# A fused attention and expert layer: order of division and spreads, weight loads by one expert, and one queue for the last read

### Which function is being tuned?

```python
q, k, v = split(x @ w_qkv.T)                      # heads of 8
attn = softmax(where(0 <= i - j < 64, q @ k.T / sqrt(8), -inf))
x = layernorm(x + (attn @ v) @ w_out.T + b_out)
topv, topi = top_k(x @ gate_w + gate_b, 2)
probs = softmax(topv)
for e in range(8):
    z = (x @ w1[e] + b1[e]) * (x @ w2[e] + b2[e])     # 128 -> 256
    y = silu(z @ wg[e] + bg[e]) @ w3[e] + b3[e]       # 256 -> 256 -> 128
    out += sum(probs * (topi == e)) * y
x = layernorm(x + out)
```

### What does the change do?

In even steps from -2 to 12 VectorE's division of the values of t-2 and its splitting of the keys move ahead of the two spreads of the maxima of t+1; in the other steps the division moves ahead of them too. PE and ScalarE make the keys earlier in the same step. SP loads one expert's weights (four DMAs) in each odd step from 1 to 13 and in step 2, where it loaded two experts' in each even step of the loop. At the end SP issues all four reads, where SP issued quarters 0 and 2 and ScalarE quarters 1 and 3.

```diff
@@ SP, slot
-                if s is None and t[1] % 2 == 0:
+                if s == 2 or t[1] % 2 and has(s, 1, STEPS - 3):
 
-                    e = t[0] * 4 + (t[1] - 4)
+                    e = E - 1 if s == 2 else t[0] * 2 + (t[1] - 1) // 2
                     for c, w in enumerate((w1, w2)):
-                        eng.dma_start(w_up[:, bass.ds(e, 2), c, :],
-                                      w[bass.ds(e, 2)].rearrange("e h f -> h e f")).then_inc(experts_loaded, 16)
+                        eng.dma_start(w_up[:, bass.ds(e, 1), c, :],
+                                      w[bass.ds(e, 1)].rearrange("e h f -> h e f")).then_inc(experts_loaded, 16)
...
@@ SP, end
-            for q in (0, 2):
+            for q in range(4):
                 load_two(eng, q)
@@ ACT, slot
                 if has(s, 0, STEPS - 1):
                     exps(t, 0)
+                if t[1] % 2 == 0 and has(s, -2, STEPS - 4):
+                    keys(unit_at(t, 2))
                 if has(s, 3, STEPS + 2):
                     x1_T(later(t, -3))
                 if odd:
                     tokens_T(unit_at(t, 3))
-                if t[1] % 2 == 0 and has(s, -2, STEPS - 4):
-                    keys(unit_at(t, 2))
@@ ACT, end
-            eng.wait_ge(all_sent, 1)
-            for q in (1, 3):
-                load_two(eng, q)
@@ DVE, slot
-                if find:
-                    spread_top(top_t, 0, 0)
-                    spread_top(top_t, 0, 1)
                 if adds:
                     denominators(res_t)
                     divide(res_t)
                 if t[1] % 2 == 0 and has(s, -2, STEPS - 4):
                     split_keys(unit_at(t, 2))
+                if find:
+                    spread_top(top_t, 0, 0)
+                    spread_top(top_t, 0, 1)
```

More of the change, by code:

```diff
@@ L485, in slot @@
                     eng.dma_start(routed[SPARE:SPARE + P, :], pad[:, :]).then_inc(spare_written, 16)
-                if s is None and t[1] % 2 == 0:
-                    e = t[0] * 4 + (t[1] - 4)
+                if s == 2 or t[1] % 2 and has(s, 1, STEPS - 3):
+                    e = E - 1 if s == 2 else t[0] * 2 + (t[1] - 1) // 2
                     for c, w in enumerate((w1, w2)):
-                        eng.dma_start(w_up[:, bass.ds(e, 2), c, :],
-                                      w[bass.ds(e, 2)].rearrange("e h f -> h e f")).then_inc(experts_loaded, 16)
+                        eng.dma_start(w_up[:, bass.ds(e, 1), c, :],
+                                      w[bass.ds(e, 1)].rearrange("e h f -> h e f")).then_inc(experts_loaded, 16)
                     for held, w in ((w_gate, wg), (w_down, w3)):
-                        eng.dma_start(held[:, bass.ds(e, 2), :, :].rearrange("p e c n -> p (e c) n"),
-                                      w[bass.ds(e, 2)].rearrange("e (c p) n -> p (e c) n", p=P)).then_inc(experts_loaded, 16)
+                        eng.dma_start(held[:, bass.ds(e, 1), :, :].rearrange("p e c n -> p (e c) n"),
+                                      w[bass.ds(e, 1)].rearrange("e (c p) n -> p (e c) n", p=P)).then_inc(experts_loaded, 16)
                 if has(s, 4, STEPS - 1):
@@ L739, in _ @@
             eng.wait_ge(early_chain, EARLY_LINKS)
-            eng.wait_ge(experts_loaded, 16 * (2 * E + 4))
+            eng.wait_ge(experts_loaded, 16 * (4 * E + 4))
             run_end(piece, tile_slot)
```

### What does the profiler show before the change?

The page is one execution under the profiler, slowest core; times in us unless marked ns, Lnnn a source line. Parts: engine busy times, 40 slices in busy tenths (PEclk is TensorE's granted clock), DMA queues, the critical chain, the costliest instruction groups (busy, mean ns, idle before and its releaser), DMA issues.

```text
span 310.6 us, 7631 instructions
## 1 busy us (share of the span) xinstructions
PE 241.7 (78%) x1791; PEld 176.3 (57%) x1791; DVE 215.9 (70%) x714; ACT 154.1 (50%) x410; POOL 160.7 (52%) x290
## 2 busy tenths in 40 slices
PE   2479699999799969697597878699999999995000
PEld 1158486767577757485355555566766766764000
DVE  6489678898588867856646677677777867774091
ACT  3548678686587866335125633244444334332043
POOL 6647025676646674747643652223464554656151
PEclk9999999999799998979669999999999999999555
DMA  4664562776949475864320112211111111100522
GB/s 122 198 155 129 154 177 87 202 227 185 268 123 283 144 216 181 228 222 155 110 63 1 40 50 68 77 37 52 44 46 41 51 31 52 48 18 7 203 102 102
DMA packets 30756, 36.50 MB, mean 118 GB/s; under 512 B 4716, under 2 KB 25838, under 8 KB 30592
## 3 DMA queue, kind: packets, MB, share of 16 engines
q1 hardware_dynamic: 27632, 29.69, 33.7%
q0 software_dynamic: 2336, 4.37, 4.3%
q10 hardware_dynamic: 752, 2.03, 2.0%
HBM read 25.48 MB, written 11.05 MB: 118 GB/s over the span
## 4 chain that ended last, share of the span: by engine, by line
PE 48%; DVE 13%; issue 12%; DMA 11%; SPq 5%; POOL 5%; ACT 3%; ACTq 1%; DVEq 1%; POOLq 0%
PE bank L1582 9%; PE bank L1554 8%; PE bank L1545 6%; DMA k_stack<-k_scratch 3%; PE bank L1416 3%; PE bank L1397 3%; PE bank L1401 3%; PE bank L1577 2%; DVE shift L968 2%; PE bank L1570 2%; DMA expert_out<-probs,tile_x 2%; DVE top L958 2%; DMA routed<-rows,place 2%; SPq L409 2%; DMA w_up<-expert_out 2%
## 5 line engine op out<-in xcount | busy, mean ns | idle before, releaser
L717 POOL DMA_INDIRECT expert_out<-probs,tile_x x39 | 40.3, 1035 | 58.3 <-DVE probs L1276 56.3
L817 ACT ACTIVATE probs<-bank 128x512 f32<-128x512 f32 x64 | 34.9, 592 | 20.9 <-PE bank L1401 20.6
L666 POOL DMA_INDIRECT routed<-rows,place x32 | 33.2, 1039 | 21.8 <-issue 16.9
L1582 PE MATMUL bank<-w_up,x_unit 128*128 x78 | 41.9, 620 | 0.0
L1554 PE MATMUL bank<-w_gate,x_all 128*128 x156 | 40.4, 382 | 0.5 <-DVE v_aug L1267 0.5
L1281 DVE TENSOR_TENSOR w_rows<-bank,b_up 128x512 f32<-128x512 f32 x39 | 26.9, 689 | 18.4 <-PE bank L1582 18.3
L1545 PEld LDWEIGHTS bank<-w_down,xT 128*128 128x128 f32 x156 | 20.4, 190 | 31.1 <-issue 31.1
L892 ACT COPY x_unit<-bank 128x128 f32<-128x128 f32 x39 | 10.3, 265 | 55.4 <-PE bank L1562 55.4
L968 DVE TENSOR_TENSOR shift<-top,delta_block 64x256 fp32r<-64x256 f32 x64 | 29.1, 455 | 11.5 <-PE bank L1401 9.0
L1397 PE MATMUL bank<-q_stack,k_stack 128*128 128x256 f32 x128 | 28.3, 304 | 10.5 <-issue 8.1
L958 DVE TENSOR_REDUCE top<-bank 128x4 f32<-128x384 f32 x64 | 33.5, 549 | 2.0 <-PE bank L1380 1.2
(11 more groups left out here) (177 smaller groups left out, 531.2 us busy)
## 6 DMA issues: line engine op xcount, KB each, us to landing
k_stack<-k_scratch SPq DMA_DIRECT2D x28, 160.0 KB
q_stack<-q_scratch SPq DMA_DIRECT2D x62, 64.0 KB
tile_x<-routed SPq DMA_DIRECT2D x39, 65.0 KB, 1.8
k_scratch<-k_parts SPq DMA_DIRECT2D x7, 320.0 KB, 2.5
q_scratch<-q_parts SPq DMA_DIRECT2D x8, 256.0 KB
w_up<-in_L_ffn_w_dram SPq DMA_DIRECT2D x8, 256.0 KB, 4.2
w_gate<-in_L_ffn_wg_dram SPq DMA_DIRECT2D x4, 512.0 KB, 5.1
b_up<-in_L_ffn_b_dram SPq DMA_DIRECT2D x2, 1024.0 KB, 6.4
```

What stands on the lines that cost most here:

```text
L666: eng.indirect_dma_start(routed, bass.IndirectOffsetOnAxis(ap=place[i][:, k:k + 1], axis=0), rows[i][:, k, :], None, bounds_check=SPARE + ...
L717: eng.indirect_dma_start(expert_out, bass.IndirectOffsetOnAxis(ap=tile_x[i][:, P:P + 1].bitcast(I32), axis=0), y[i][:, :], None, bounds_ch ...
L817: eng.activation(probs[t[1] % 2][a][:, 512 * h:512 * h + 512], t_bank[h][:, :], ACT.Exp).then_inc(probs_ready, 1)
L1582: eng.matmul(up_bank[:, :], tile_xT[n[1] % 2][:, :], of_expert(w_up, e[0])).then_inc(up_made, 1)
```

### How fast was the old version?

| what | value |
|---|---|
| time, median of 3 runs | 311.71 us |
| time of the profiled execution | 312.34 us |
| its span in the trace | 310.6 us |
| PE matmul busy | 241.7 us (78%) |
| VectorE (DVE) busy | 215.9 us (70%) |
| GpSimd (POOL) busy | 160.7 us (52%) |
| ScalarE (ACT) busy | 154.1 us (50%) |
| DMA, mean | 118 GB/s |
| VectorE spreads (L968) | 64 of 455 ns |
| granted PE clock, mean | 0.928 of full |

### Did it help?

Change in run time: -3.0%.

The changed kernel takes 303.13 us, the median of ten runs (302.36 to 304.98). The kernel before took 312.58 us beside it (median of ten, 310.64 to 316.03). The ratio is 0.9702, with a 95% interval of 0.9666 to 0.9737. Ratios leave disturbed runs out, so that they can differ from the ratio of two medians; with few runs their intervals are wide.

A forecast was written before the change was run, and what follows sets the result against it. The prediction took PE as nearly always busy in attention, with gaps from late stacks and divided values. Its terms: 311.7 - 4.5 (stacks) - 2.5 (order) + 1 (early loads) - 1.5 (last read) = 304.2 us, range 299.5 to 309.5.

The forecast's parts named there:

- the late stacks: In attention, PE's waits before a unit's first score matmul: 4.5 us of 8.1 go, and 2 to 3 us per unit at SP.
- the place: In SP's queue, half the weights go into each odd step, behind the query store instead of ahead of it.
- the loads, 3.5 us net: In attention, 4.5 us gained at PE's waits for stacks, less 1 us for weights now loaded in steps 1 to 3.
- The 1 us taken off for loads in early steps: In steps 1 to 3, weights newly loaded there cost 1 us, since some stacks were close though SP had room.
- the order, 2.5 us: In attention, division ahead of two spreads of 0.455 us cuts PE's waits for divided values, 5.5 us in nine, by 2.5 us.
- the last read, 1.5 us: At the end, quarter 0 alone on the engines: of 4.9 us before VectorE starts, about 2 fixed, 1.5 us saved.
- The slower side: In attention, odd-step weights delay scatters and query stacks, sixteen more SP issues add about a microsecond per unit: 315 us, chance 0.06.

### Why was the prediction right?

**The main cause is the size of the weight bursts.** Before, two experts' weights were loaded at a time, 1.28 MB in four DMAs. They shared the 16 DMA engines with the query store, the scatters and the stacks. SP, which issues weights, stores and stacks in order, waited 17.3 us for the scatters and the query store from 60 to 125 us of the trace, so that the stacks of a unit came late and PE stood before its first score matmul. In the changed kernel SP's waits for transfers in that stretch are 0.2 us. With the loads changed to one expert's at a time behind the query store, and nothing else changed, the kernel took 305.54 us against 313.12. With one expert's weights kept in the old place, ahead of the query store, it took 303.86 us against 312.48, so the size alone suffices for most of the 9.4 us. These gains are medians; the ratios, 0.9865 (0.9732 to 0.9998) and 0.9781 (0.9705 to 0.9858), make them 4.2 and 6.8 us. Smaller bursts also mean twice as many steps with a burst in them; the runs did not part the two.

**Right: which wait pays.** The prediction put the largest term on the late stacks and explained them by the 6.7 us between query store and stacking in SP's queue. It expected 2 to 3 us less there in each unit. It is 2.9 and 2.8 us less in two units, 1.2 us less in one, and 0.4 us more in the first. It also expected 4.5 us of PE's waits to go; all waits for stacks fell from 10.6 to 6.0 us. But 1.9 us of these 4.6 is a wait at 35 us (2.4 us before, 0.5 after), where the kernel before had no weights on the queue yet, and it hardly reached what follows: the value matmuls at 40 us came only 0.2 us sooner.

**Right in part: the place.** The prediction gave the smaller bursts and their place behind the query store as one reason. Place alone, with double bursts behind the store, gave 308.2 us against 313.1; half bursts ahead of the store gave 303.9 against 312.5. The place counts when bursts are large; with small ones no gain from it was seen.

**Mis-sized: the loads, 3.5 us net where 7.6 were measured by medians (4.2 by the ratio).** The sum counted only idle time. Before the change, two of the late stacks were followed by 4 to 5 us in which PE was busy at a granted clock down to 0.50, which costs an estimated 1.7 us each by the stretches of the trace; in the changed kernel both losses are gone, and a third, behind the gap at 79 us, is in both kernels. With the loads alone changed the granted clock is 1.00 from 60 to 130 us. The 1 us taken off for loads in early steps is not settled. The changed kernel has a wait of 1.5 us for stacks at 50 us that the kernel before did not have, and at 55 us it was 0.35 us behind; but the kernel with the same early loads and the old order has no such wait, and at 69 us the changed kernel was 0.3 us ahead.

**Mis-sized: the order, 2.5 us.** The prediction took each wait for the divided values as a gain at the end. With the order alone changed the kernel took 312.58 us against 313.12, no difference (ratio 0.9996). PE's waits for the divided values fell by 3 us, but its waits for stacks rose by 0.9 us, and 2.4 us came up before the next maxima, whose spreads stand later. In the changed kernel the order is worth about 1.4 us by medians, likely and not settled.

**Mis-sized: the last read, 1.5 us.** The traces show 0.4 to 0.9 us, and the time of that part alone shows nothing (313.29 us against 313.12). The step that failed took 2 us of 4.9 as fixed and halved the rest, on the ground that the first quarter would have the engines alone. With all four reads on one queue it still needed 4.1 to 4.3 us. The Trainium skill (Trainium Kernel Development and Optimization, Key Constraints) says that DMAs from SP, ScalarE and GpSimd run on the same 16 engines and interleave, and that several issuers save only issue time. The trace agrees on the issue time: one issuer took 1.78 us to issue four reads where two took 0.89 us side by side. The longer issue cost nothing at the end, which came 16.1 us after the first sum in both kernels.

**The slower side did not come.** The prediction feared that sixteen more issues at SP and weights ahead of the scatters would make each unit later. Each of these issues costs 0.4 to 0.5 us of SP's queue, but SP had the time: it waited 12.4 us for VectorE from 60 to 125 us, and for no scatter.

**In part this was luck.** The sum was nearer than its parts: by medians 4.1 us too little for the loads stood against 1.1 to 2.5 us too much for the order and 0.6 to 1.1 us too much for the last read.

### What carries over to other kernels?

Where prefetches share the DMA engines with transfers on the critical path, cut the prefetch into smaller bursts and spread them over more steps; here that gave more (303.9 us) than a better place for the full bursts (308.2 us). Read the issuing engine's own waits to see whether it is late because of transfers or because of another engine. When a change shortens an engine's wait, look for the next wait on the same engine: here an order that let PE arrive earlier at a late transfer gave nothing while the transfer was late. And price an idle gap of PE with the clock behind it, not by its length alone.

### What did the runs show of the hardware?

Two gaps in PE's work, of 2.8 and 2.4 us, were each followed by matmuls at a granted clock down to 0.50 (1.2 GHz). What that costs shows in the same score matmul: 277 ns at its fastest, and 415 to 435 ns in the four that follow the gap of 2.1 us at 79 us in the kernel before (granted clock 0.56). The length of the gap alone does not tell it. In the changed kernel a gap of 1.41 us, at 79 us, was followed by 2.5 us at 0.50, and one of 2.03 us, at 124 us, by none at all; nor was the gap of 2.43 us that ended at 35 us in the kernel before (granted clock 1.00 from 20 to 45 us). The Trainium skill (TensorE: Matmul & The Clock Gate, Part 1) describes a monitor that halves PE's clock when it sees too little activity and restores it under load. The trace agrees on the two levels and on the direction; what sets the gaps apart, no run here shows.
